# Cross-attention and routed experts on one core: a ring of twenty blocks, other orders at both ends, and two projections in three float32r passes

## The edit

Five things, taken together.

The ring `HR` has 20 places instead of 12. SP reads the first addresses of a phase before it waits for the scattered rows, and the instructions that check a value read into a register against its bounds are left out on SP and PE.

The output projection of all batches, and the queries of batches 3 to 7, are made in three passes of float32r instead of a float32 matmul: high x high, high x low, low x high. POOL splits Wq and Wo into high and low parts in iteration 0 (`split_weights`). ACT's copies now round to the high part (`xH`, `oH`), and DVE subtracts it from PSUM for the low part (`x_low`, `norm_low`); PE waits for these.

In iteration 0 the keys of batch 3 are moved in front of the turn of the maxima, with four matmuls on a constant behind them (`keep_warm`), and DVE makes the maxima before the low part of the queries.

In iteration 7 the turn of the normalised output of batch 6, its copy and its projection come earlier, the router's logits of batch 5 later; the turned hidden rows of batches 5 and 6 get the bank `PJ`. After the loop the hidden turn of batch 6 and the ranks of batch 5 stand before the block step 2 on PE, and ACT and DVE follow.

The diff, cut to its core:

```diff
-    HR = 12
+    HR = 20
...
+        def hidden_bank(b):
+            return PJk if B - 3 <= b < B - 1 else TRk
...
             for p in range(2):
                 sp.wait_ge(s("v_be"), 2 * p + 1)
+                load_addresses(p, 0)
                 sp.wait_ge(s(f"d_z{p}"), 16)
                 sp.wait_ge(s(f"d_sc{p}"), 16 * NSP[p])
...
+            def split_weights(n, w):
+                pool.wait_ge(s(f"d_w{w}"), 16)
+                pool.tensor_copy(wH[:, n, :, :], w_nat[:, w, :, :]).then_inc(s("g_wH"), 1)
+                pool.wait_ge(s("g_wH"), n + 1)
+                pool.tensor_tensor(wL[:, n, :, :], w_nat[:, w, :, :], wH[:, n, :, :].bitcast(F32),
+                                   ALU.subtract).then_inc(s("g_wL"), 1)
...
                     rsqrt1(A + 1)
                 if i == -1:
                     output_bias()
+                if i == 0:
+                    split_weights(0, 0)
+                    split_weights(1, 3)
...
+                if b >= 3:
+                    pe.wait_ge(s("v_xL"), b - 2)
+                    pe.wait_ge(s("g_wL"), 1)
                 for m in range(KC):
-                    t = full(PJk[:, m, :], lambda k: w_nat[:, 0, k, m * P:(m + 1) * P], lambda k: xT[:, k, :])
+                    cols = slice(m * P, (m + 1) * P)
+                    if b < 3:
+                        t = full(PJk[:, m, :], lambda k: w_nat[:, 0, k, cols], lambda k: xT[:, k, :])
+                    else:
+                        t = three(PJk[:, m, :], [lambda k: wH[:, 0, k, cols], lambda k: wL[:, 0, k, cols]],
+                                  [lambda k: xH[:, k, :], lambda k: xL[:, k, :]])
...
             def c_project(b):
-                pe.wait_ge(s("a_oT"), b + 1)
+                pe.wait_ge(s("v_oL"), b + 1)
...
-                        t = pe.matmul(PJk[:, h, :], oT[:, k, h * P:(h + 1) * P], w_nat[:, 3, k, :],
-                                      start=False, stop=(k == KC - 1))
+                        pe.matmul(PJk[:, h, :], oH[:, k, half], wH[:, 1, k, :], start=False, stop=False)
+                        pe.matmul(PJk[:, h, :], oH[:, k, half], wL[:, 1, k, :], start=False, stop=False)
+                        t = pe.matmul(PJk[:, h, :], oL[:, k, half], wH[:, 1, k, :], start=False, stop=(k == KC - 1))
...
                             if i < B - 1:
                                 c_norm_turn(C)
+                            else:
+                                c_project(C)
...
+                        if i == 0:
+                            read("v_va", A)
+                            a_keys(A + 1)
+                            keep_warm(4, RT)
                         if isM:
                             read("v_slot", R - 1)
                             turn_max(M)
...
             c_norm_turn(B - 1)
+            c_hidden_turn(B - 2)
+            r_ranks(B - 3)
             block_step(2)
+            pe.wait_ge(s("a_hT"), B - 1)
             c_project(B - 1)
-            c_hidden_turn(B - 2)
             block_step(3)
...
             block_step(0)
             block_step(1)
+            hidden(B - 2)
             norm_high(B - 1)
-            hidden(B - 2)
+            hidden_high(B - 2)
             block_step(2)
-            hidden_high(B - 2)
...
+            def x_low(b):
+                v.wait_ge(s("a_xT"), b + 1)
+                if b >= 4:
+                    v.wait_ge(s("p_q"), b)
+                v.tensor_tensor(xL[:, :, :], PJk, xH[:, :, :].bitcast(F32), ALU.subtract).then_inc(s("v_xL"), 1)
+
+            def norm_low(b):
+                v.wait_ge(s("a_oT"), b + 1)
+                if b >= 1:
+                    v.wait_ge(s("p_op"), b)
+                v.tensor_tensor(oL[:, :, :], TRk, oH[:, :, :].bitcast(F32), ALU.subtract).then_inc(s("v_oL"), 1)
...
-            slots(B - 3)
             normalise(B - 1)
             hidden_offset(B - 2)
+            norm_low(B - 1)
+            route_choice(B - 3)
+            slots(B - 3)
             block_step(2)
```

More of the change, by code:

```diff
@@ L246, in _, with load_addresses @@
             rows = {}
-            def load_block(j):
-                p, n = (1, j - NBP[0]) if j >= NBP[0] else (0, j)
-                if n % 4 == 0:
-                    some = range(n, min(n + 4, NBP[p]))
-                    _, values = nc.values_load_multi_w_load_instructions(
-                        ra[0:1, p, some.start:some.stop], (mybir.EngineType.SP,), min_val=0, max_val=E * CAPR - P)
-                    rows.update(zip(some, values))
+            def load_addresses(p, n):
+                some = range(n, min(n + 4, NBP[p]))
+                _, values = nc.values_load_multi_w_load_instructions(
+                    ra[0:1, p, some.start:some.stop], (mybir.EngineType.SP,), min_val=0, max_val=E * CAPR - P,
+                    skip_runtime_bounds_check_because="a block starts at most CAPR - P rows into its expert's range")
+                rows.update(zip(some, values))
+            def load_block(j):
+                p = phase_of_block(j)
+                n = j - NBP[0] * p
+                if n % 4 == 0 and n:
+                    load_addresses(p, n)
                 if j >= HR:
@@ L577, in block_step @@
                         _, values = nc.values_load_multi_w_load_instructions(
-                            be[0:1, p, some.start:some.stop], (mybir.EngineType.PE,), min_val=0, max_val=E - 1)
+                            be[0:1, p, some.start:some.stop], (mybir.EngineType.PE,), min_val=0, max_val=E - 1,
+                            skip_runtime_bounds_check_because="DVE takes the minimum with E - 1")
                         experts.update((NBP[0] * p + a, v) for a, v in zip(some, values))
@@ L609, in read, with keep_warm @@
                     pe.wait_ge(s(name), per * (b + 1))
-            def keep_warm(n):
+            def keep_warm(n, bank=SC[3]):
                 for _ in range(n):
-                    pe.matmul(SC[3][:, :], warm[:, 0:P], warm[:, :], start=True, stop=True)
+                    pe.matmul(bank[:, :], warm[:, 0:P], warm[:, :], start=True, stop=True)
             pe.wait_ge(s("c_warm"), 1)
@@ L865, in _ @@
                             hidden_high(R)
+                        if i == B - 1:
+                            norm_high(C)
                         if isA:
@@ L1138, in _ @@
                             ln1_stats(A + 1)
+                        if isA and A >= 3:
+                            x_low(A)
+                        if i == B - 1:
+                            norm_low(C)
                     if f == 5:
-                        if isR:
+                        if isR and i < B - 1:
                             if R == 0:
@@ L1145, in _ @@
                             ln1_apply(A + 1)
-                        if isA:
+                        if isC and i < B - 1:
+                            norm_low(C)
+                        if isA and i:
                             queries_low(A)
@@ L1150, in _ @@
                             maxima(M, 1)
+                        if i == 0:
+                            queries_low(A)
                     if f == 7:
-                        if isR:
+                        if isR and i < B - 1:
                             route_choice(R)
```

46 lines of the change are left out of this document (30 added, 16 removed).

## What the kernel has to compute

```python
x = x + xattn(layernorm(x), ctx, Wq, bq, Wk, bk, Wv, bv, Wo, bo, masks)   # softmax(q k^T / 4) v, then @ Wo.T + bo
hs = layernorm(x).reshape(-1, 256)
probs = softmax(hs @ router_w + router_b)
idx = argmax(probs); gate = probs[idx]
x = x + gate * (hs @ expert_w[idx] + expert_b[idx])
```

## Where the time went without the edit

| what | value |
|---|---|
| runs, us | 226.42, 224.93, 226.40; median 226.4 |
| the profiled execution, us | 226.55 |
| its span, first to last instruction, us | 224.6 |
| TensorE's mean granted clock | 0.969 |
| busy share PE, DVE, ACT, POOL | 87%, 61%, 55%, 31% |

### One profiled run, no edit

One profiled execution on the slowest core, in us unless ns is written; L12 is line 12 of the kernel. 1 busy time (PEld: TensorE's weight loads), 2 busy tenths in 40 slices (PEclk: granted clock), 3 DMA queues, 4 the chain that ended last, 5 costly groups with the idle time before them and its releaser, 6 DMA issues.

```text
span 224.6 us, 4998 instructions
## 1 busy us (share of the span) xinstructions
PE 195.3 (87%) x1652; PEld 135.7 (60%) x1652; DVE 137.3 (61%) x479; ACT 124.4 (55%) x273; POOL 69.6 (31%) x106
## 2 busy tenths in 40 slices
PE   7999896999999999999999899888799783698740
PEld 2757564666676766767767555555688572587530
DVE  4488854689668867885982973974667460314220
ACT  2574665575775676586487365275547341537420
POOL 6312610040110330121130040130444577456472
PEclk9999997999999999999999999999999999599996
DMA  6899400005000010010010010013631433535110
GB/s 218 292 345 350 131 4 0 3 3 193 1 3 0 4 47 3 0 52 0 3 49 3 0 47 3 0 50 98 186 101 53 124 104 97 141 106 155 39 39 0
DMA packets 14649, 17.12 MB, mean 76 GB/s; under 512 B 2686, under 2 KB 12957, under 8 KB 14624
## 3 DMA queue, kind: packets, MB, share of 16 engines
q1 hardware_dynamic: 11698, 10.67, 15.9%
q0 software_dynamic: 2208, 4.24, 5.2%
q10 hardware_dynamic: 720, 1.91, 2.3%
HBM read 10.43 MB, written 8.21 MB: 83 GB/s over the span
## 4 chain that ended last, share of the span: by engine, by line
PE 69%; DVE 11%; issue 6%; ACT 5%; another core or an unknown queue 2%; DMA 2%; POOL 2%; POOLq 0%; SPq 0%; ACTq 0%; DVEq 0%
PE ps L424 14%; PE ps L603 11%; PE ps L534 6%; PE ps L494 6%; DVE nm L1058 6%; PE ps L490 6%; PE ps L418 5%; PE ps L464 4%; PE ps L505 4%; PE ps L587 4%; PE ps L468 3%; ACT pr L740 2%; DMA ctxs<-in_ctx_dram 2%; PE ps L601 2%
## 5 line engine op out<-in xcount | busy, mean ns | idle before, releaser
L740 ACT ACTIVATE pr<-ps 120x512 f32<-120x512 f32 x64 | 33.0, 602 | 19.3 <-PE ps L494 19.3
L1058 DVE TENSOR_REDUCE nm<-ps 128x4 bf16<-128x480 f32 x64 | 37.6, 650 | 5.0 <-PE ps L468 4.0
L366 POOL DMA_INDIRECT out_dram<-ob,hb x30 | 29.6, 985 | 19.7 <-DVE ob L1091 12.2
L1091 DVE SCALAR_TENSOR_TENSOR ob<-ps,hb,ob 128x256 f32<-128x256 f32 x30 | 14.0, 482 | 29.6 <-PE ps L603 18.3
L603 PE MATMUL ps<-ew,bT 128*128 x120 | 32.1, 393 | 0.0
L352 POOL TENSOR_TENSOR rs<-ve,mhalf 128x2 f32<-128x2 f32 x8 | 5.7, 708 | 72.8 <-DVE ve L938 72.8
L720 ACT ACTIVATE bT<-ps 128x256 f32<-128x256 f32 x30 | 11.3, 380 | 29.8 <-PE ps L587 14.4
L603 PEld LDWEIGHTS ps<-ew,bT 128*128 128x128 f32 x120 | 21.7, 199 | 1.9
L587 PE MATMUL ps<-identf,hb 128*128 128x128 f32 x60 | 12.2, 289 | 10.7 <-ACT bT L720 6.1
L328 POOL TENSOR_TENSOR rs<-ve,mhalf 128x2 f32<-128x2 f32 x8 | 5.7, 707 | 47.7 <-DVE ve L938 44.6
L490 PE MATMUL ps<-tT,sel 128*120 128x512 bf16 x64 | 18.6, 405 | 0.4
(11 more groups left out here) (143 smaller groups left out, 373.9 us busy)
## 6 DMA issues: line engine op xcount, KB each, us to landing
hb<-rows_by_expert SPq DMA_DIRECT2D x30, 130.0 KB
rows_by_expert<-zer SPq DMA_DIRECT2D x2, 1040.0 KB, 9.5
xr<-in_x_dram SPq DMA_DIRECT2D x8, 256.0 KB, 4.7
ew<-in_expert_w_dram SPq DMA_DIRECT2D x2, 1024.0 KB, 10.4
ctxs<-in_ctx_dram ACTq DMA_DIRECT2D x1, 840.0 KB, 4.9
out_dram<-ob,hb POOLq DMA_INDIRECT x30
w_nat<-in_Wk_dram ACTq DMA_DIRECT2D x1, 256.0 KB, 3.4
w_nat<-in_Wq_dram ACTq DMA_DIRECT2D x1, 256.0 KB, 4.3
```

The lines of the kernel that those rows point to most:

```text
L366: pool.indirect_dma_start(out_rows, bass.IndirectOffsetOnAxis(ap=hb[:, j % HR, C_ID:C_ID + 1].bitcast(U32), axis=0), ob[:, j % HR, :], Non ...
L740: act.activation(pr[:, r, :, :], SC[r][0:S, :], ACT.Exp, scale=SCALE).then_inc(s("a_exp"), 1)
L1058: v.tensor_reduce(nm[:, b % 2, h, :, 2 * r:2 * r + 2], SC[r][:, 0:G * S].rearrange("p (c e s) -> p c e s", c=KC, e=2), AX_X, ALU.max, nega ...
```

## Measured

Run time went down by 0.77%.

The change makes the kernel 0.8% faster: median 224.47 us (20 runs) against 226.45 us (20 runs), ratio 0.9923, 95% interval 0.9900 to 0.9946, or 1.74 us. The ratio leaves out the slow runs (over 1.5% above the fastest of their kernel) and is not the quotient of the two medians, which lie 1.98 us apart. The forecast was 223.8.

| stage | before, us | after, us | difference |
|---|---|---|---|
| up to iteration 0 | 21.09 | 21.03 | -0.06 |
| iterations 0 and 1 | 34.89 | 33.18 | -1.71 |
| iterations 2 to 5 | 72.16 | 70.91 | -1.25 |
| iteration 6 | 15.89 | 15.70 | -0.19 |
| iteration 7 | 13.42 | 11.69 | -1.73 |

A forecast was written before the change was run, and what follows sets the result against it. PE and DVE were taken to bind a full iteration together, POOL's stores the end. On the profiled 226.55, -0.74 - 1.9 + 0 + 0 gave 223.9, or 223.8 for the median; range 218.5 to 228.0.

The forecast's parts named there:

- signs of being right: Queries about 1.4, four iterations near 17.85, clock 1.00 and turn near 35.8 in iteration 0, maxima last, three or four long pauses.
- sign of being wrong: Any of: iterations near 17.3, a pass near 0.217, iteration 0's `ln1_apply` above 2 us, last stage under 43 us.
- Three passes of float32r: Loop iterations: `queries_low` starts 0.26 earlier in each of four, 0.3 lost in iteration 1, nothing in 6; -0.74 us.
- The rival of 0.217 a pass: Queries and projections: weight load and matmul run one after the other, making it slower, about 235 us; chance 4%.
- Iteration 0, -1.9: Turn of the maxima to first scores: keys and warm matmuls fill PE's wait, clock stays full, 3.92 becomes 2.0.
- the short end: Iteration 0: POOL's weight split holds DVE's `ln1_apply` for only 1.93 us, against an upper estimate of 5.3.
- The rival of no gain: Iteration 0: POOL's split holds DVE throughout, leaving the time at about 226 us; chance 16%.
- Both ends, 0: Iteration 7 and after: filling 1.97 us without matmuls gains about 1.9, eaten by the ranks' wait for `route_choice(5)`; value 0.
- The bound of +2.4: Iteration 7 and the steps after the loop: the most the reordering there could cost, +2.4 us.
- Ring and stores, 0: Last stage: POOL's stores decide, and twenty places, early addresses and dropped checks save only covered time; 0, bounds -5.3 and +2.2.
- the rival with fewer pauses: After `scatter(7)`: the stall before it or one POOL pause disappears, 218.5 to 221.6, about 220 us; chance 30%.
- Slower by the end: Last projection: `scatter(5)` right before `store_block(0)` holds its completion signal 3.1, one more pause of 2.2; 229 us; chance 8%.

The follow-up runs named there:

- the order alone: Kernel before with only iteration 0's new order (batch 3's keys and four constant matmuls before the turn, maxima before the queries' low part): ratio 0.9941.
- reordering only the tail: Changed kernel, iteration 7 untouched; after the loop block step 2, batch 5's ranks, last projection, then batch 6's hidden turn: median 221.46 us, ratio 0.9816.
- the float32 kernel: Changed kernel with both projections as float32 matmuls, without the weight split and VectorE's subtractions: median 224.04 us, ratio 0.9880.

## Looking back

### Why the prediction was right, and where it was not

**Direction and size.** 223.8 was forecast, 224.47 measured; the gain was 1.7 to 2.0 us instead of 2.6. The forecast among the cases was the one that came, but that it came so near is in part luck. In the profiled executions the passes gave 0.53 more than forecast, both ends cost 1.86 that the sum puts at 0, and the part behind `scatter(7)`, also put at 0, was 1.45 shorter. The last is within what executions differ by there: it took 43.99 without the subtractions and 45.67 with iteration 0 put back, and neither edit touches that part.

**The signs.** Of the signs of being right, the iterations (17.73 on average), the clock and the turn in iteration 0 (35.86) and the maxima that end last before the turn came; the queries took 1.52 instead of 1.4, and only one pause was over 2 us, not three or four. One sign of being wrong came too: `ln1_apply` of iteration 0 took 2.03, over the 2 us that were named.

**Three passes of float32r, -0.74.** Mis-sized: the loop shows -1.27 (iteration 1 +0.17, from score to score; 2 to 5 -1.25; 6 -0.19). The 0.26 an iteration came out as 0.31, but by another path than I gave. I let `queries_low` follow `ln1_apply` and `norm_low` on DVE, with ACT's high part no longer late. The run without subtractions shows that DVE's list does not bind; PE's queries do, at the head of the chain to the maxima. Their saving is the gain: 0.29, since a pass costs 0.118 and the first of a row 0.20, not 0.113. The 0.113 was a mean of unlike records: of the 0.34, the two turns of 128 columns took 0.14 and the float32r product 0.20 (starts at 184.65, 184.78 and 184.99), so that it lies near 0.118 is luck. The projection's saving, as large, gives almost nothing, as the run with it alone shows. That PE's 5.2 us would mostly not reach the end was right. In iteration 1 I took 0.3 lost; it was 0.17.

**Load beside matmul.** The rival of 0.217 a pass is refuted: 0.118. By the sentence of the Trainium skill (TensorE: Matmul & The Clock Gate, Part 3) that the prediction cites it should not be, and the trace disagrees with that sentence again.

**Iteration 0, -1.9.** Right in the two traces: 1.93 to the first scores, turn at 35.86 (forecast 35.8), and the split held DVE about as long as the short end said (`ln1_apply` 2.03, while POOL's four took 0.61 + 1.27 + 0.68 + 1.28 = 3.84). DVE got through between them: its pair ended at 32.48, just behind POOL's second instruction (32.32). The Trainium skill (SBUF — State Buffer, "Who interferes with whom") has the engine that comes first hold the shared port for its whole instruction, with the other fully blocked; the trace agrees in so far as the pair was held longer than its undisturbed 0.74, and not for all of the 3.84. The rival of no gain, in which the split holds DVE throughout, did not come. Not foreseen: the fall of the clock is not in every execution, so that the term is 1.9 against an execution that has it and 0.2 against one that has not; the order alone measured 1.3 (0.9941).

**Both ends, 0.** This is the step that failed. The mechanism was named in the prediction (hidden rows of batch 6 on ACT, low part of batch 7, `route_choice(5)`, ranks, projection), but I let it eat only what iteration 7 gains. It ate 4.36 against 1.73: besides the waits of 0.61 and 1.22 on PE, the clock fell, by the estimate above 1.85 of the 4.36. The wait of 1.22 is not needed for the fall: without the subtractions it is gone, the clock fell all the same, and the stretch took 9.22. Up to `scatter(7)` the loss is 1.86 net (4.36 - 1.73 - 0.77). Putting the end back (0.9834) and reordering only the tail (0.9816) both take away some 2 us (2.0 and 2.4), so the loss is shown and its place too. The bound of +2.4 held.

**Ring and stores, 0.** Not contradicted: the ring of twelve is within the noise, and SP's wait is gone without a shorter time that could be told. The pauses shrank by 1.27 in the profiled execution, but the kernel before alone gave 6.82 and 5.94 in two executions, so this is no proof of the rival with fewer pauses. It may be why the profiled execution lies 0.93 under its median.

**Slower by the end.** POOL did issue `scatter(5)` and store 0 back to back (160.01 to 163.71), but the residual of batch 7 started on DVE at 163.55, just behind the projection's last pass (163.24, 0.28 long): its signal was not held. The loss came from the order of the lists and the clock behind it.

### What to carry to other kernels

When a multi-pass product gets cheaper, follow the chain that ends last through the other engines and count only the product at its head: here the queries' passes paid, the projection's did not. When steps are moved ahead in a list, write down for each what it waits for, on every engine in between; one step that waits (the ranks of batch 5, until 158.52) held back a projection whose last operand was ready at 157.80. An idle stretch of PE can cost twice, since the clock may fall behind it: with the same waits of 1.36 and 0.61 ahead, the block's product took 1.91 without the subtractions and 1.02 in float32. And before an agreement of two medians is taken for a cause, look in the trace for where the time went: with iteration 0 put back the median came out as forecast, and most of the difference in its trace lay in the tail.

### What was not expected of the hardware

After one and the same wait of 1.86 to 1.89 us, with the same matmuls ahead of it, the granted clock fell to 0.50 at once in one execution, a microsecond later in another, and not at all in a third (the changed kernel with iteration 0 put back). In the tail it fell behind waits of 1.37, 0.61 and 1.22 us (the changed kernel) and behind waits of 1.36 and 0.61 alone (without the subtractions), and did not fall behind 1.37 and 0.61 in the float32 kernel. So the lengths of the waits alone don't tell whether it falls; what does was not found.

Spacing GpSimd's indirect stores from 1.285 to 1.43 or 1.485 us took most of the pauses away (6.26 to 2.12 in one kernel, 6.98 to 1.24 in another) and hardly changed the time behind `scatter(7)` (44.71 to 44.81, 45.36 to 45.01): the pauses were not the loss that they looked like, and DVE's waits of nearly 4 us for products stayed. What holds those back was not found.
